# The queries' bias moved from two evacuating engines into a product on TensorE

## The chip, the cores and the metric

The kernel runs on one core of one Trainium2 chip. The metric is the device time of one execution in microseconds; of several runs the median is taken. The engines of the core are TensorE (PE; its weight loads are shown as PEld), VectorE (DVE), ScalarE (ACT), GpSimd (POOL) and SyncE (SP), and sixteen DMA engines move data.

## The reference

The input `x` has 2 sequences of 1024 tokens with 256 features, the context `ctx_1024` has 2 x 77 tokens of 256 features. The block is a gated cross-attention followed by a gated mixture of experts:

```python
q = split_heads(layernorm(x) @ q_w.T + q_b)        # 16 heads of 16 features
k = split_heads(context @ k_w.T + k_b)
v = split_heads(context @ v_w.T + v_b)
scores = einsum('bhqd,bhkd->bhqk', q, k) / sqrt(16) # masked positions are -inf
x = x + tanh(g_xattn[0]) * (softmax(scores) @ v)
# experts: 8, each 256 -> 1024 -> 256 with gelu; each token goes to its best 2
x = x + tanh(g_ffn[0]) * moe(layernorm(x))
```

`q_b` has 256 values drawn with a spread of 0.645. It is a true term of the result: it changes the scores of every query.

## The kernel before

Everything is float32 in its result, and most products are made of 16-bit parts: a value is split into a high part (rounded to float16) and a low part (the rest, in float16), and a product is the sum of high x high, high x low and low x high.

**Stages.** First a set-up: weights of keys, values and queries arrive, keys and values of the context are projected, and constants are made by GpSimd. Then come the attention steps. The 2048 tokens are 16 tiles of 128, and the loop `attention_steps` (lines 334 to 338) is written out for steps s = 0 to 23, as a software pipeline. In step s, TensorE makes the queries of tile s, the scores of tile s-1, the transposed probabilities and the context sum of tile s-3 and the expert logits of tile s-5; ScalarE and VectorE evacuate all of this and also convert the experts' weights for tile s-2 into high and low parts (lines 674, 732 on ScalarE, 1358 on VectorE, 604 on GpSimd). In between, VectorE chooses experts for groups of four tiles, in small pieces that `route()` puts behind each of its larger operations. Last comes the experts' stage: 23 jobs of one or two blocks of 128 token rows.

**The queries of a tile.** ScalarE normalises the tile (line 651), TensorE transposes it (868), ScalarE writes its high part `xnT` (695) and VectorE its low part (1284). TensorE then makes the query product, 2 groups of 128 columns with 6 matmuls each (896 to 900), in the bank half `pQ`. `qT` is laid out with the feature in the partition, so the bias is one value per partition, `qb16`, which is `q_b` times 16 (line 635). ScalarE writes the high part with one operation a group (720 to 722), VectorE the low part, also one a group (1337 to 1341), with a piece of the routing behind each. `q_hi` and `q_lo` count these operations; VectorE waits for both of ScalarE's.

**Order.** Each engine runs its own program in the order written; there is no planner. Semaphores tie the engines. What waits for `q_lo` on TensorE: the transposes of the next step (852 and 868), because they overwrite the same bank, and the scores of the tile (922).

**The set-up on VectorE.** After the low part of the query weights (line 1038), it waits for the value product of TensorE and adds the value bias (1043), scales a gain (1046), and enters step 0, whose first work is line 1284; behind this, still in step 0, it makes the block-diagonal keys of sequence 0 (1216). GpSimd makes those of sequence 1 (513) on its own, as soon as the keys' low part exists. ScalarE's queue issues six small transfers at its start: both projection biases, two gains, the mask, the gate weights.

The buffer `rows` (128 partitions, 8 slots of 265 float32) holds a small integer ramp in its first slot during set-up and is otherwise unused until step 4, in which line 1300 first writes it.

## Time and profile before

| | |
|---|---|
| Median of 3 runs | 414.1 us (412.55 to 417.54) |
| The profiled execution | 412.41 us, span 410.4 us |
| TensorE busy | 350.4 us (85%) |
| VectorE busy | 268.4 us (65%) |
| ScalarE busy | 194.9 us (47%) |
| GpSimd busy | 182.5 us (44%) |
| Mean granted clock of TensorE | 0.888 |

The span runs from the first to the last instruction in the trace; the profiled execution's own time is 2.0 us longer. Shares of busy time are means over stages with different limits, so the table alone does not say which engine bounds which stage. The attention steps end and the experts' stage begins at 184 us. Durations in the rows below come from this one execution. "PEclk" in a row is the clock that TensorE was granted, as a share of 2.4 GHz; 0.5 is the lower level, 1.2 GHz. In a row of the timeline, "x12" means that twelve instructions were merged, and the time is from the first one's start to the last one's end.

### The profile page before, as it was taken

How to read it: one execution, taken by the hardware profiler on the slowest of the kernel's cores; microseconds unless marked ns; L12 is line 12 of the kernel's file. 1: busy time of each engine (PE TensorE's matmuls, PEld its weight loads, DVE VectorE, ACT ScalarE, POOL GpSimd, SP SyncE). 2: the span in 40 equal slices, each digit the busy share in tenths (PEclk: the TensorE clock that was granted, in tenths of full speed). 3: DMA queues.
4: the chain of work that ended last, by engine and by line, in shares of the span. 5: the costliest groups of instructions: out<-in, count | busy, mean ns of one | idle time of the engine just before them, and what ended most of it. 6: DMA issues, size and time to landing. Idle time of an engine off the chain costs nothing.

```text
span 410.4 us, 10136 instructions
## 1 busy us (share of the span) xinstructions
PE 350.4 (85%) x3458; PEld 311.8 (76%) x3458; DVE 268.4 (65%) x689; ACT 194.9 (47%) x363; POOL 182.5 (44%) x258
## 2 busy tenths in 40 slices
PE   2748799978978895529999999999999999999990
PEld 1537687767767695427999889999999998999980
DVE  1689688888987989589654444444455556667730
ACT  2359988869786793023333233333333333323320
POOL 7436635474884787836022333333333322253331
PEclk9969886689686886558999999999999999999996
DMA  6999993000110121246233333333322222243212
GB/s 203 330 369 341 329 322 127 15 13 15 67 67 14 41 80 65 81 120 213 55 54 54 54 54 54 54 54 54 54 44 45 46 27 33 35 69 58 28 24 26
DMA packets 31143, 38.83 MB, mean 95 GB/s; under 512 B 3435, under 2 KB 27960, under 8 KB 31096
## 3 DMA queue, kind: packets, MB, share of 16 engines
q1 hardware_dynamic: 22856, 28.38, 21.6%
q0 software_dynamic: 7248, 9.72, 13.6%
q8 instruction: 31, 0.51, 0.5%
q10 hardware_dynamic: 992, 0.09, 0.2%
q14 instruction: 16, 0.13, 0.1%
HBM read 25.28 MB, written 12.90 MB: 93 GB/s over the span
## 4 chain that ended last, share of the span: by engine, by line
PE 69%; DVE 11%; ACT 6%; issue 5%; DMA 4%; POOL 2%; SPq 1%; POOLq 0%; DVEq 0%; ACTq 0%
PE pS L983 25%; PE pP L1001 24%; PE pO L832 5%; PE pP L823 4%; PE pT L898 2%; ACT W L732 2%; DMA prob<-in_v_b 2%; POOL token_rows L536 2%; DVE mx L1268 1%; PE pS L933 1%; PE pT L868 1%; PE pO L954 1%; DVE prob L1276 1%; PE pT L954 1%; DMA out<-rows,blk_tok 1%
## 5 line engine op out<-in xcount | busy, mean ns | idle before, releaser
L619 POOL DMA_INDIRECT out<-rows,blk_tok x39 | 62.5, 1602 | 148.9 <-ACT rows L757 127.4
L1001 PE MATMUL pP<-W 128*128 x936 | 105.8, 273 | 0.0
L1001 PEld LDWEIGHTS pP<-W 128*128 128x128 f16 x936 | 91.3, 98 | 10.4
L983 PE MATMUL pS<-probT,W 128*128 128x256 f16 x768 | 88.0, 275 | 0.1
L1513 DVE CAST W<-prob 128x512 f16<-128x512 f32 x78 | 33.7, 432 | 80.5 <-PE pP L1001 73.8
L983 PEld LDWEIGHTS pS<-probT,W 128*128 x768 | 75.8, 99 | 9.8 <-issue 0.5
L746 ACT ACTIVATE prob<-pS 128x512 f32<-128x512 f32 x78 | 46.6, 597 | 53.4 <-PE pS L983 53.4
L757 ACT ACTIVATE rows<-pP,blk_w 128x256 f32<-128x256 f32 x39 | 16.8, 472 | 88.6 <-PE pP L1001 88.6
L1515 DVE TENSOR_TENSOR W<-prob,W 128x512 f16<-128x512 f32 x78 | 54.1, 694 | 2.7
L604 POOL TENSOR_TENSOR W<-W 128x256 f16<-128x256 f32 x72 | 51.3, 741 | 7.5 <-ACT W L732 7.5
L832 PE MATMUL pO<-vbd,probT 128*128 128x51 f32 (+1 forms) x320 | 45.4, 296 | 0.0
L832 PEld LDWEIGHTS pO<-vbd,probT 128*128 128x128 f32 (+1 forms) x320 | 43.9, 216 | 0.2
L536 POOL DMA_INDIRECT token_rows<-rows,sloti x32 | 34.1, 1064 | 9.2 <-issue 8.7
L823 PE MATMUL pP<-ident,prob 128*128 128x128 f32 (+1 forms) x160 | 33.2, 356 | 5.3 <-ACT probT L666 4.0
L823 PEld LDWEIGHTS pP<-ident,prob 128*128 128x128 f32 (+1 forms) x160 | 24.2, 182 | 10.6 <-ACT probT L666 6.4
L674 ACT ACTIVATE W<-W 128x1024 f16<-128x1024 f32 x32 | 31.9, 1051 | 0.0
L666 ACT ACTIVATE probT<-pP 128x512 f32<-128x512 f32 (+1 forms) x48 | 22.7, 492 | 9.2 <-PE pP L823 8.7
L1276 DVE TENSOR_TENSOR prob<-pS,mx 128x616 f32<-128x616 f32 x32 | 25.2, 794 | 0.4
L898 PE MATMUL pT<-xnT,wqs 128*128 128x128 f16 x192 | 17.9, 260 | 8.5 <-DVE xnT L1284 8.5
L713 ACT ACTIVATE prob<-prob 128x1232 f32<-128x1232 f32 x16 | 19.6, 1224 | 10.8 <-DVE prob L1276 10.8
L898 PEld LDWEIGHTS pT<-xnT,wqs 128*128 128x128 f16 x192 | 16.0, 125 | 9.6 <-DVE xnT L1284 9.6
L1268 DVE TENSOR_REDUCE mx<-pS 128x16 f32<-128x1232 f32 x16 | 22.9, 1431 | 0.0
(195 smaller groups left out, 427.8 us busy)
## 6 DMA issues: line engine op xcount, KB each, us to landing
W<-in_w SPq DMA_DIRECT2D x16, 1024.0 KB, 5.9
rows<-token_rows SPq DMA_DIRECT2D x39, 132.5 KB, 2.7
X<-in_x SPq DMA_DIRECT2D x4, 512.0 KB, 9.0
out<-X SPq DMA_DIRECT2D x16, 128.0 KB, 2.3
token_rows<-wqs SPq DMA_DIRECT2D x8, 132.5 KB
out<-rows,blk_tok POOLq DMA_INDIRECT x39, 4.2
token_rows<-rows,sloti POOLq DMA_INDIRECT x32, 2.8
prob<-in_wkT SPq DMA_DIRECT2D x1, 256.0 KB, 3.2
```

Source lines behind the costliest of these rows:

```text
L536: pool.indirect_dma_start(out=xs[:, :], out_offset=bass.IndirectOffsetOnAxis(ap=sloti[:, g % 2, c, k:k + 1], axis=0), in_=rows[:, g % 2 * ...
L604: ins = pool.tensor_tensor(W[:, j * 2 + c, 1, n:n + PIECE], Wf[:, j * 2 + c + AHEAD, n:n + PIECE], W[:, j * 2 + c, 0, n:n + PIECE], ALU.su ...
L619: pool.indirect_dma_start(out=out[:, :], out_offset=bass.IndirectOffsetOnAxis(ap=blk_tok[:, n:n + 1], axis=0), in_=yb[:, i % 2, h, :], in_ ...
L674: act.activation(W[:, j * 2 + c, 0, :], Wf[:, j * 2 + c + AHEAD, :], ACT.Copy, scale=WSCALE).then_inc(w_hi, 1)
L746: act.activation(hid[:, n % NS, :], hbank[n % NS][:, 0:512], ACT.Gelu_apprx_tanh, scale=1.0 / WSCALE).then_inc(h_act, 1)
L823: mm = pe.transpose(pP[0:n, r % 2, (c - 4 * r) * P:(c - 4 * r + 1) * P], prob[:, ap, c * P:c * P + n], ident[:, :])
L832: mm = pe.matmul(pO[:, head0[c] * VW:(head0[c] + CH) * VW], probT[0:n, c * P:(c + 1) * P], vbd[0:n, at(b), c, :].rearrange("p o n -> p (o ...
L898: mm = pe.matmul(pQ[:, g * P:(g + 1) * P], wqs[:, ws, k, g * P:(g + 1) * P], xnT[:, a, xp, k, :], start=(n == 0), stop=(n == 3 * KD - 1))
L983: mm = pe.matmul(hbank[s % NS][:, m * w:(m + 1) * w], w1c, xT[:, xp, k, :], start=(n == 0), stop=(n == 3 * KD - 1))
L1001: mm = pe.matmul(ybank[i % 2][:, h * D:(h + 1) * D], hidS[:, s % NS, hp, m * w + h * P:m * w + (h + 1) * P], We[:, at(e), 2 + f // (KF // ...
L1513: dve.tensor_copy(hidS[:, n, 0, :], hid[:, n, :]).then_inc(h_hi, 1)
L1515: dve.tensor_tensor(hidS[:, n, 1, :], hid[:, n, :], hidS[:, n, 0, :], ALU.subtract).then_inc(h_lo, 1)
```

## The change

`q_b` is no longer a value per partition. It arrives as one row of 256 values copied to 96 partitions (`qrest`, which lies in slots 2 and 3 of `rows`). VectorE multiplies it by 16/32 and splits it into three bfloat16 parts in `qrow`: partitions 0 to 31 hold the high part, 32 to 63 the rest's high part, 64 to 95 what is then left. A product of these 96 rows with a matrix of ones adds all rows up, so each part counts 32 times, and the sum is the bias, the same for each token. This product (96 rows, 128 columns) is issued ahead of the six matmuls of each group, as the first of its accumulation. The seven operations that make the parts stand on VectorE between lines 1038 and 1043.

The product in `pQ` then already has the bias. ScalarE writes the high part of both groups in one operation, VectorE the low part in one, and both pieces of the routing come behind it. `q_hi` and `q_lo` count tiles. On ScalarE's queue the transfer of `qb` goes, and one for `qrest` comes behind the mask's. The operation that made `qb16` goes.

```diff
--- before.py
+++ after.py
@@ -158,11 +158,11 @@
         pairm = sb("pairm", [P, 2, 1], F32)
         chunkm = sb("chunkm", [P, NC, CH], F32)
         maskrow = sb("maskrow", [P, B, 1, LK], BF16)
-        qb = sb("qb", [P, NG], F32)
-        qb16 = sb("qb16", [P, NG], F32)
+        qrow = sb("qrow", [3 * 32, D], BF16)
         kb = sb("kb", [P, NG], F32)
         gains = sb("gains", [P, 4], F32)
         gffn = sb("gffn", [P, 1], F32)
+        qrest = rows[0:3 * 32, 2:4, 0:D]
         iota_i = rows[:, :, :].rearrange("p a d -> p (a d)")[:, 0:2 * NU].bitcast(I32).rearrange("p (s j) -> p s j", s=2)
         stat1 = xn2T[:, :, :].rearrange("p a d -> p (a d)")[:, 0:NT * 6].rearrange("p (t s) -> p t s", t=NT)
         mv1 = sb("mv1", [P, NT, 2], F32)
@@ -240,6 +240,8 @@
         head_made = sem("head_made")
         pair_made = sem("pair_made")
         tanh_done = sem("tanh_done")
+        qb_in = sem("qb_in")
+        qb_part = sem("qb_part")
         qb_done = sem("qb_done")
         wq_hi = sem("wq_hi")
         wq_lo = sem("wq_lo")
@@ -623,16 +625,15 @@
 
         @block.scalar
         def _(act):
-            act.dma_start(qb[:, :], q_b).then_inc(small_in, 16)
             act.dma_start(kb[:, :], k_b).then_inc(small_in, 16)
             act.dma_start(gains[:, 0:1], g_xattn.rearrange("(o d) -> o d", o=1).broadcast_to([P, 1])).then_inc(gains_in, 16)
             act.dma_start(gains[:, 1:2], g_ffn.rearrange("(o d) -> o d", o=1).broadcast_to([P, 1])).then_inc(gains_in, 16)
             act.dma_start(maski[:, :, :], mask.rearrange("(o b) k -> o b k", o=1).broadcast_to([P, B, LK])).then_inc(mask_in, 16)
+            act.dma_start(qrest[:, 0, :], q_b.rearrange("(o d) -> o d", o=1).broadcast_to([3 * 32, D])).then_inc(qb_in, 16)
             act.dma_start(gate[:, :, :], gate_w.rearrange("(k p) e -> p k e", p=P)).then_inc(gate_in, 16)
             act.wait_ge(gains_in, 32)
             act.activation(gains[:, 2:4], gains[:, 0:2], ACT.Tanh).then_inc(tanh_done, 1)
-            act.wait_ge(small_in, 32)
-            act.activation(qb16[:, :], qb[:, :], ACT.Copy, scale=QSCALE).then_inc(qb_done, 1)
+            act.wait_ge(small_in, 16)
             for g in range(NG):
                 act.wait_ge(k_ps, 1)
                 act.activation(kTf[:, g, :], pK[:, g * B * LK:(g + 1) * B * LK], ACT.Identity,
@@ -641,7 +642,6 @@
             act.activation(kTs[:, 0, :, :], kTf[:, :, :], ACT.Copy).then_inc(kT_hi, 1)
             act.wait_ge(wq_in, 16)
             act.activation(wqs[:, 0, :, :], wq[:, :, :], ACT.Copy, scale=QSCALE).then_inc(wq_hi, 1)
-            act.wait_ge(qb_done, 1)
 
             def normalise(t):
 
@@ -717,9 +717,7 @@
                     act.wait_ge(q_ps, t + 1)
                     if some(t - 1):
                         act.wait_ge(s_ps, t - 1)
-                    for g in range(NG):
-                        act.activation(qT[:, a, 0, g, :], pQ[:, g * P:(g + 1) * P], ACT.Identity,
-                                       bias=qb16[:, g:g + 1]).then_inc(q_hi, 1)
+                    act.activation(qT[:, a, 0, :, :], pQ.rearrange("p (g n) -> p g n", g=NG), ACT.Copy).then_inc(q_hi, 1)
                 if live(s + 1):
                     normalise(s + 1)
                 if grp is not None and grp < NT // GT - 2 and u == 1:
@@ -846,8 +844,8 @@
                     pe.wait_ge(xn2_ready, t + 1)
 
                     pe.wait_ge(xnT_lo, min(s, NT) if isinstance(s, int) else s)
-                    if some(NG * min(s, NT) if isinstance(s, int) else NG * s):
-                        pe.wait_ge(q_lo, NG * min(s, NT) if isinstance(s, int) else NG * s)
+                    if some(min(s, NT) if isinstance(s, int) else s):
+                        pe.wait_ge(q_lo, min(s, NT) if isinstance(s, int) else s)
                     for k in range(KD):
                         mm = pe.transpose(pT[:, k * P:(k + 1) * P], rows[:, r, k * P:(k + 1) * P], ident[:, :])
                     mm.then_inc(xn2T_ps, 1)
@@ -862,8 +860,8 @@
 
                     if some(t):
                         pe.wait_ge(xnT_lo, t)
-                    if some(NG * t):
-                        pe.wait_ge(q_lo, NG * t)
+                    if some(t):
+                        pe.wait_ge(q_lo, t)
                     for k in range(KD):
                         mm = pe.transpose(pT[:, k * P:(k + 1) * P], xn[:, a, k * P:(k + 1) * P], ident[:, :])
                     mm.then_inc(xnT_ps, 1)
@@ -892,11 +890,16 @@
                 t, a = s, u % 2
                 if live(t):
                     pe.wait_ge(xnT_lo, t + 1)
+                    if isinstance(t, int) and t == 0:
+                        pe.wait_ge(qb_done, 2)
+                        pe.wait_ge(const_made, CONSTS)
                     for g in range(NG):
+                        pe.matmul(pQ[:, g * P:(g + 1) * P], qrow[:, g * P:(g + 1) * P], ones[0:3 * 32, :],
+                                  start=True, stop=False)
                         for n, (ws, k, xp) in enumerate([(ws, k, xp) for k in range(KD)
                                                          for ws, xp in ((0, 0), (0, 1), (1, 0))]):
                             mm = pe.matmul(pQ[:, g * P:(g + 1) * P], wqs[:, ws, k, g * P:(g + 1) * P],
-                                           xnT[:, a, xp, k, :], start=(n == 0), stop=(n == 3 * KD - 1))
+                                           xnT[:, a, xp, k, :], start=False, stop=(n == 3 * KD - 1))
                     mm.then_inc(q_ps, 1)
                 if s == 0:
                     values_spread()
@@ -919,7 +922,7 @@
                     if isinstance(t, int) and t == 0:
                         pe.wait_ge(kbd_done, B * NG * 2)
                         pe.wait_ge(mask_done, 1)
-                    pe.wait_ge(q_lo, NG * (t + 1))
+                    pe.wait_ge(q_lo, t + 1)
 
                     if some(t * 2):
                         pe.wait_ge(shift_done, t * 2)
@@ -1037,6 +1040,20 @@
             dve.wait_ge(wq_hi, 1)
             dve.scalar_tensor_tensor(out=wqs[:, 1, :, :], in0=wq[:, :, :], scalar=QSCALE, in1=wqs[:, 0, :, :],
                                      op0=ALU.mult, op1=ALU.subtract).then_inc(wq_lo, 1)
+
+            dve.wait_ge(qb_in, 16)
+            dve.tensor_scalar(qrest[:, 0, :], qrest[:, 0, :], QSCALE / 32, None, ALU.mult).then_inc(qb_part, 1)
+            dve.wait_ge(qb_part, 1)
+            dve.tensor_copy(qrow[:, :], qrest[:, 0, :]).then_inc(qb_part, 1)
+            dve.wait_ge(qb_part, 2)
+            dve.tensor_tensor(qrest[:, 1, :], qrest[:, 0, :], qrow[:, :], ALU.subtract).then_inc(qb_part, 1)
+            dve.wait_ge(qb_part, 3)
+            dve.tensor_copy(qrow[32:64, :], qrest[32:64, 1, :]).then_inc(qb_done, 1)
+            dve.tensor_copy(qrow[64:96, :], qrest[64:96, 1, :]).then_inc(qb_part, 1)
+            dve.wait_ge(qb_part, 4)
+            dve.tensor_tensor(qrest[64:96, 0, :], qrest[64:96, 1, :], qrow[64:96, :], ALU.subtract).then_inc(qb_part, 1)
+            dve.wait_ge(qb_part, 5)
+            dve.tensor_copy(qrow[64:96, :], qrest[64:96, 0, :]).then_inc(qb_done, 1)
             dve.wait_ge(v_ps, 1)
             dve.wait_ge(const_made, CONSTS)
             for b in range(B):
@@ -1045,7 +1062,6 @@
             dve.wait_ge(tanh_done, 1)
             dve.tensor_scalar(gffn[:, :], gains[:, 3:4], 1.0 / WSCALE, None, ALU.mult).then_inc(final_done, 1)
             dve.wait_ge(final_done, 1)
-            dve.wait_ge(qb_done, 1)
 
             SELECT = 11
             SHARE = 14
@@ -1333,12 +1349,11 @@
                     block_diagonal_keys()
                 t, a = s, u % 2
                 if live(t):
-                    dve.wait_ge(q_hi, NG * (t + 1))
-                    for g in range(NG):
-                        dve.scalar_tensor_tensor(out=qT[:, a, 1, g, :], in0=pQ[:, g * P:(g + 1) * P],
-                                                 scalar=qb16[:, g:g + 1], in1=qT[:, a, 0, g, :],
-                                                 op0=ALU.add, op1=ALU.subtract).then_inc(q_lo, 1)
-                        route()
+                    dve.wait_ge(q_hi, t + 1)
+                    dve.tensor_tensor(qT[:, a, 1, :, :], pQ.rearrange("p (g n) -> p g n", g=NG), qT[:, a, 0, :, :],
+                                      ALU.subtract).then_inc(q_lo, 1)
+                    route()
+                    route()
                 t = s - 5
                 if live(t):
                     dve.wait_ge(logit_ps, t + 1)
@@ -1545,7 +1560,7 @@
         "g_xattn": laid(inputs["g_xattn"]),
         "g_ffn": laid(inputs["g_ffn"]),
         "wqT": laid(np.asarray(inputs["L0_xattn_q_w"]).T[:, order]),
-        "q_b": laid(np.asarray(inputs["L0_xattn_q_b"])[order].reshape(-1, P).T),
+        "q_b": laid(np.asarray(inputs["L0_xattn_q_b"])[order]),
         "wkT": laid(np.asarray(inputs["L0_xattn_k_w"]).T[:, order]),
         "k_b": laid(np.asarray(inputs["L0_xattn_k_b"])[order].reshape(-1, P).T),
         "wvT": laid(np.asarray(inputs["L0_xattn_v_w"]).T),
```

## Rows read from the trace of the kernel before

**Rows 1.** Windows of two attention steps and of the experts' stage; the first line names the columns.

```profile
core 0: us, PE busy (x) PEld busy (x) DVE busy (x) ACT busy (x) POOL busy (x), PEclk, DMA share, GB/s
31.49:38.30 6.81, 5.45 (x74) 4.68 (x72) 6.50 (x14) 6.79 (x13) 3.88 (x6) 1.00 0.96 323
63.38:71.58 8.20, 7.83 (x74) 7.29 (x74) 6.98 (x15) 6.38 (x13) 3.54 (x7) 0.63 0.26 88
184.00:410.40 226.40, 215.26 (x2114) 194.50 (x2114) 121.87 (x275) 72.86 (x140) 69.34 (x46) 0.97 0.31 55
```

**Rows 2.** Chain that ended last, its start: start us, us, engine, tile, line.

```profile
15.02 0.44 DVE xnT L1284
...
15.51 0.84 PE pT L898 x12
```

**Rows 3.** Timeline of the start: start us, us, engine, line, operation, idle time before it.

```profile
2.71 0.45 ACTq L630 DMA_DIRECT2D probT<-in_mask  x1
...
11.05 0.63 ACT L643 ACTIVATE wqs<-prob 128x512 f16<-128x512 f32 x1 [1.84 <-DMA prob<-in_wqT]
...
11.71 0.69 DVE L1038 SCALAR_TENSOR_TENSOR wqs<-prob,wqs 128x512 f16<-128x512 f32 x1 [0.90 <-ACT wqs L643]
...
12.81 1.64 POOL L513 TENSOR_TENSOR kbd<-prob,pairm 128x154 f16<-128x154 f16 x4
...
14.10 0.75 DVE L1043 TENSOR_TENSOR probT<-pS,prob 77x256 f32<-77x256 f32 x2 [1.70 <-PE pS L791]
```

**Rows 4.** Single lines of VectorE: durations in ns, minimum, median, maximum; first and last start.

```profile
L1300 DVE TENSOR_SCALAR rows<-X,mv,rstd x16: 383/406/808, 41.5 to 172.5; 128x256 f32<-128x256 f32 x16
...
L1284 DVE TENSOR_TENSOR xnT<-pT,xnT x16: 414/423/425, 15.0 to 140.4; 128x256 f16<-128x256 f32 x16
```

**Rows 5.** Costliest groups on the page: busy us, mean ns, idle before.

```profile
L1513 DVE CAST W<-prob 128x512 f16<-128x512 f32 x78 | 33.7, 432 | 80.5 <-PE pP L1001 73.8
```

**Rows 6.** DMA issues: count, KB each, us to landing.

```profile
probT<-in_mask ACTq DMA_DIRECT2D x1, 77.0 KB, 7.4
```

**Rows 7.** Timeline of the step from 32 us, ScalarE and VectorE.

```profile
32.58 0.38 ACT L695 ACTIVATE xnT<-pT 128x256 f16<-128x256 f32 x1
32.85 2.00 ACT L674 ACTIVATE W<-W 128x1024 f16<-128x1024 f32 x2
...
33.67 0.41 DVE L1284 TENSOR_TENSOR xnT<-pT,xnT 128x256 f16<-128x256 f32 x1
34.00 0.79 DVE L1276 TENSOR_TENSOR prob<-pS,mx 128x616 f32<-128x616 f32 x1
...
34.83 1.23 ACT L713 ACTIVATE prob<-prob 128x1232 f32<-128x1232 f32 x1
...
35.97 0.61 ACT L721 ACTIVATE qT<-pT,qb 128x128 f16<-128x128 f32 x2
...
36.46 0.60 ACT L651 ACTIVATE xn<-X,shift,rstd 128x256 f32<-128x256 f32 x1
...
36.67 0.58 DVE L1338 SCALAR_TENSOR_TENSOR qT<-pT,qb,qT 128x128 f16<-128x128 f32 x2
...
37.16 1.22 DVE L1358 SCALAR_TENSOR_TENSOR W<-W 128x1024 f16<-128x1024 f32 x1
```

**Rows 8.** Chain that ended last, the query product and its evacuation in later steps.

```profile
34.60 0.67 PE pT L898 x12
...
51.54 1.28 PE pT L898 x12
...
60.65 0.36 ACT qT L721
...
98.18 0.26 DVE qT L1338
...
140.84 1.46 PE pT L898 x12
```

**Rows 9.** Timeline at 27 us: the query product of step 2 and TensorE's idle time.

```profile
27.37 1.46 PE L898 MATMUL pT<-xnT,wqs 128*128 128x128 f16 x12 [4.90 <-DVE xnT L1284]
```


## The prediction

> **What bounds the kernel now.** I read the windows first, to part the kernel into stages and to see which engine fills them; then the chain that ended last, for the pieces that carry the end; then the timeline around each line that the diff touches, because only there can one see whether an operation is waited for. [rows 1] The experts' stage, from 184 us to the end, takes 226 us, has TensorE busy for 215 of them, and holds nothing that the change touches. So everything is decided in the 184 us before, in the attention steps (one for each of 16 tiles of 128 queries, numbered 0 to 15). Two such steps stand in [rows 1]. In the first (31.49 to 38.30, 6.81 us) ScalarE is busy for 6.79 us and VectorE for 6.50, while TensorE at the full level (2.4 GHz) has 1.4 us to spare. In the second (63.38 to 71.58, 8.20 us) the granted clock is 0.63, mostly the lower level (1.2 GHz), and TensorE is the full engine with 7.83 us. The change takes work off the two engines that bound the first kind and adds work to the one that bounds the second.
>
> **Part one: the start.** In the chain VectorE makes the low part of tile 0's input (L1284, 15.02), which releases the first query product (L898, 15.51) [rows 2]; ahead of it on VectorE stands the adding of the value bias (L1043, 14.10) [rows 3]. Before L1043 VectorE idles 1.70 us, from the end of L1038 at 12.40, and waits for TensorE's value product [rows 3]. The change puts seven dependent operations just there, ahead of L1043. What they cost beyond 1.70 us goes whole into the path, for from there the chain has VectorE and TensorE by turns without a gap, to the first exponential at 28 us.
>
> Their durations: one product with a constant over 96x256, nearest L1300 (128x256, float32, both ends in SBUF), 0.41 us median [rows 4]. Two differences over 256 columns, nearest L1284 (128x256, 0.42) [rows 4]. Four casts of 256 columns: a cast of 512 took 0.432 [rows 5]; with the shortest L1300 of 256 columns (0.38) as the upper bound and half the 512-column cast (0.22) as the lower, I take 0.30, and 0.23 for the one cast that follows another without waiting. Sum 0.41 + 2 x 0.42 + 3 x 0.30 + 0.23 = 2.4 us, and some 0.03 us for each of six handovers: 2.6 us. With the casts at 0.22 and no handovers it would be 2.2, the lower bound.
>
> Two things may be added. From 12.81 GpSimd has four products of the block-diagonal keys, 1.64 us, at the same time as these operations [rows 3]. L1300 shows what such company does: 0.38 us at its least, 0.81 at its most [rows 4]. Between nothing and all of 1.6 us I take 0.4, one collision of the size seen. The Trainium skill has a rule for this (SBUF — State Buffer, "Who interferes with whom"): VectorE's float32 copies and scalar products, and its operations with two SBUF inputs, share a port pair with GpSimd, and whoever comes second waits for the whole instruction. By that rule all seven operations can be held up, and the sum would take the 1.6 us; the doubled L1300 agrees with it, the undoubled ones (median 0.41) show that one operation seldom pays.
>
> The second is the transfer: the bias is now fetched as 96 rows of 1 KB instead of 1 KB in all, from ScalarE's queue directly behind the mask, whose transfer took 7.4 us [rows 6] from its issue at 2.71 [rows 3]. It should be there by 11, before VectorE wants it at 12.4. But it shares the DMA engines with the query weights, for which L643 and so L1038 wait. 96 KB at 323 GB/s (the first window of [rows 1]) are 0.3 us; between nothing and that I take 0.2. So the chain is 2.6 + 0.4 + 0.2 = 3.2 us and the path grows by 3.2 - 1.7 = **1.5 us**, bounds 0.5 (2.2 - 1.7) and 2.8 (2.6 + 1.6 + 0.3 - 1.7).
>
> On ScalarE's queue one issue (qb) and one small operation (L635) go. Cost and gain nothing: what covers them is ScalarE's idle time of 1.84 us before L643, where it waits for the query weights [rows 3] (without that cover they would be worth 0.6 us), and GpSimd's key products aren't waited for until the first scores. The wait for qb_done and const_made on TensorE at step 0 comes behind xnT_lo, which VectorE signals after the whole chain, so it adds nothing.
>
> **Part two: two operations become one.** On ScalarE the pair L721 holds the engine from 35.97 to 36.46, 0.49 us; one evacuation of 128x256 from the same bank, L695, holds it from 32.58 to 32.85, 0.27 [rows 7]. Gain 0.21 to 0.22 a step. On VectorE the pair L1338 holds it from 36.67 to 37.16, 0.49, and L1284, the very operation that replaces it, from 33.67 to 34.00, 0.33 [rows 7]. Gain 0.16. From the product's end to q_lo the way shrinks from about 0.62 + 0.61 to 0.38 + 0.42 us, and the transposes L852 that wait for q_lo can start sooner; behind them TensorE waits for ScalarE's probT in the steps where it waits at all, so I count nothing for it.
>
> Where is it worth something? The chain holds L721 in six steps (2, 3, 4, 6, 8, 12; the one of step 6 is [rows 8]) and L1338 in three (1, 10, 14; that of 10 is [rows 8]). In 2 to 4 both engines are full, so VectorE's 0.16 limits: -0.48. In 6, 8 and 12: 3 x -0.21 = -0.63. The three of VectorE: -0.48. In the other steps the saved time becomes idle time. Together **-1.6 us**.
>
> **Part three: two more matmuls a step.** Twelve matmuls of 128 columns take 0.67 us at the full clock (step 3, 0.056 each) and 1.28 at the lower (step 5, 0.107) [rows 8]. The bias product has 128 columns as well; 96 or 128 rows should not matter. So 0.11 or 0.21 us a step. On the path with it: step 0 at the full clock, and steps 5, 7, 8, 11 and 15 at the lower (first and last in [rows 8]): 0.11 + 5 x 0.21 = **+1.2 us**. In steps 3 and 4 the chain shows it too, but ScalarE's next operation comes at 35.97 when the exponential (L713, from 34.83, 1.23 us) ends, not when the product does [rows 7]: nothing. Elsewhere TensorE's own idle time hides it; were it gone everywhere, 16 steps would cost up to 3.4 us.
>
> **Sum:** +1.5 - 1.6 + 1.2 = +1.1 us, one part in 400. Against the profiled execution, 412.4 us (span 410.4 and 2.0 around it), that is 413.5. The median of the three runs shown is 414.1, the lowest 412.55; on the median it would be 415.2. Two of four executions lie at 412.4 to 412.6, so I put the number between: **414.5 us**.
>
> **The rivals.** A, *faster*: the two evacuating engines bound every step and TensorE's matmuls are hidden. For it: 6.79 of 6.81 us of ScalarE [rows 1]. Against: the second window, and chain pieces of five steps at the lower clock. Price: 16 x -0.21 and a start of 0.9 us: -2.5, so 409.9 to 411.6 us (from the profile, from the median). Chance 0.20.
>
> B, *slower*: VectorE's bias chain at the start. Its place is 12.4 us, its price is all collisions and the longer transfer (+2.8), and with it half the steps find the product on the path (8 x 0.21 = 1.7) while the shorter pair ends in other waits: +4.5, so 417 to 418.6 us. For it: GpSimd's 1.64 us stand right in its way [rows 3]. Against: most of L1300 isn't slowed. It decides early: parts two and three together give 0.4, so the kernel is slower at all once the chain takes over 2.1 us. Each microsecond by which the bias landed after 12.4 would add one; to be slower by 2% (8.3 us) it would have to land 4 us late. Chance 0.16.
>
> C, *the clock*: after TensorE has idled for 4.90 us the product of step 2 runs at the lower level (12 matmuls in 1.46 us, [rows 9]); full-clock and lower-clock steps differ by 8.20 - 6.81 = 1.4 us [rows 1]. A few steps may swap their level because everything moves by a microsecond. Three steps: 4.2 us either way, so 410 to 411 or 418 to 419. The Trainium skill (TensorE: Matmul & The Clock Gate, Part 1) says that being busy releases the clock and being idle takes it back; by that rule two more matmuls a step lean to the faster side, a longer start to the slower. Nothing in the trace says which. Chance 0.12, evenly.
>
> D, *it doesn't do what it says*: one operation of 256 columns costs as much as two. L695 and L1284 speak plainly against it [rows 7]. +2.7 us, 415 to 417. Chance 0.03. The forecast, within about 2 us of its sum, keeps 0.49.
>
> **Range.** From C's and most of A's lower side to B: 410.5 to 419.0. A measurement of this kernel can tell some 2%, 8.3 us, from no change. Only C with six steps, or B with a transfer far later than the mask's, would get there: faster 0.03, within 2% 0.93, slower 0.04.
>
> **What would show it.** The bias chain between L1038 and L1043 takes near 3.2 us, and the first query product starts near 17.0 instead of 15.5. The one operation that replaces L721 takes 0.38 us, that for L1338 0.42, fourteen matmuls 0.78 or 1.5 us. A step bounded by ScalarE is 6.6 us instead of 6.8, one at the lower clock 8.4 instead of 8.2. The experts' stage starts near 185 and takes 226 us as before. The prediction is wrong if the start moves by under 0.5 or over 3 us, if the experts' stage changes its length, or if the granted clock of the attention steps shows another pattern of levels whose steps outweigh the three parts.

## The result, and the profile after

The changed kernel takes 419.16 us (median of 10 executions, 415.09 to 420.91), the kernel before in the same comparison 414.01 us (10 executions, 412.55 to 418.92). The ratio is 1.0135, 95% interval 1.0098 to 1.0172: slower by 1.35%, more than it is uncertain, and less than 2%. The forecast was 414.5 with a range to 419.0.

The kernel before has its times in two heaps: of its 139 executions in this study 83 lie at 409 to 417 us, median 413.7, and 56 above, median 418.5. The ratios leave out what is over 1.5% above a kernel's fastest, which cuts near the border of the heaps, so medians of all executions and the number over 417 us stand beside them. In this first comparison only 2 of its 10 were over 417; against the median of all 139, 415.3, the changed kernel is 3.8 us slower, not 5.1.

The profiled execution took 417.69 us, span 415.6 (before: 412.4 and 410.4). As before, I read windows first. The cuts are at the first and the sixteenth row maximum (`mx<-pS`, VectorE), which mark the first and last attention steps. Columns: window, its length, busy time of each engine with its number of operations, granted clock, share of the DMA engines, GB/s. The kernel before:

```profile
0.00:24.74 24.74, 11.76 (x94) 8.75 (x94) 12.76 (x53) 9.04 (x19) 15.17 (x69) 1.00 0.87 285
24.74:155.36 130.62, 110.30 (x1170) 96.93 (x1170) 112.05 (x268) 107.09 (x194) 80.37 (x118) 0.79 0.38 130
155.36:410.40 255.04, 228.38 (x2194) 206.13 (x2194) 143.54 (x372) 78.80 (x151) 87.01 (x72) 0.93 0.30 58
```

The changed kernel:

```profile
0.00:31.01 31.01, 16.41 (x98) 12.72 (x98) 15.27 (x59) 8.26 (x16) 15.87 (x69) 1.00 0.86 285
31.01:160.21 129.20, 108.96 (x1198) 95.48 (x1198) 110.44 (x253) 103.88 (x180) 79.90 (x118) 0.84 0.34 119
160.21:415.60 255.39, 229.13 (x2194) 206.46 (x2194) 143.49 (x372) 78.93 (x151) 86.89 (x72) 0.92 0.30 58
```

The start grew by 6.27 us, the fifteen steps behind it shrank by 1.42, the rest grew by 0.35. All of the loss lies ahead of the first row maximum. There, only four more matmuls were issued (98 against 94), yet TensorE was busy for 4.65 us longer. The timeline of the changed kernel tells why (columns: start, duration, engine, line, operation, and in brackets the idle time before it and what ended it; rows without bearing on the argument are left out):

```profile
11.76 3.69 PE L789 MATMUL pS<-prob,probT 128*77 128x256 f32 x8 [3.47 <-DMA prob<-in_v_b]
...
12.48 0.63 ACT L644 ACTIVATE wqs<-prob 128x512 f16<-128x512 f32 x1 [2.92 <-DMA prob<-in_wqT]
13.14 0.69 DVE L1041 SCALAR_TENSOR_TENSOR wqs<-prob,wqs 128x512 f16<-128x512 f32 x1 [1.17 <-ACT wqs L644]
13.75 0.28 DVE L1045 TENSOR_SCALAR rows<-rows 96x256 f32<-96x256 f32 x1
14.07 0.29 DVE L1047 CAST qrow<-rows 96x256 bf16<-96x256 f32 x1
14.38 1.92 POOL L515 TENSOR_TENSOR kbd<-prob,pairm 128x154 f16<-128x154 f16 x4
14.39 0.71 DVE L1049 TENSOR_TENSOR rows<-rows,qrow 96x256 f32<-96x256 f32 x1
15.13 0.42 DVE L1051 CAST qrow<-rows 32x256 bf16<-32x256 f32 x1
15.25 0.63 PE L866 MATMUL pT<-ident,xn 128*128 128x128 f32 x2
15.58 0.42 DVE L1052 CAST qrow<-rows 32x256 bf16<-32x256 f32 x1
16.04 0.55 DVE L1054 TENSOR_TENSOR rows<-rows,qrow 32x256 f32<-32x256 f32 x1
16.62 0.28 DVE L1056 CAST qrow<-rows 32x256 bf16<-32x256 f32 x1
16.94 0.75 DVE L1060 TENSOR_TENSOR probT<-pS,prob 77x256 f32<-77x256 f32 x2
...
18.26 0.29 PE L897 MATMUL pT<-ones,qrow 96*128 96x128 bf16 x1 [2.38 <-DVE xnT L1300]
...
19.73 4.54 PE L805 MATMUL pP<-probT 77*128 77x102 f32 x20
...
31.01 1.41 DVE L1284 TENSOR_REDUCE mx<-pS 128x16 f32<-128x1232 f32 x1
```

In the kernel before the same twenty matmuls took 2.43 us:

```profile
10.37 3.70 PE L791 MATMUL pS<-prob,probT 128*77 128x256 f32 x8 [3.25 <-DMA prob<-in_v_b]
...
13.86 0.61 PE L868 MATMUL pT<-ident,xn 128*128 128x128 f32 x2
...
16.18 2.43 PE L807 MATMUL pP<-probT 77*128 77x102 f32 x20
...
18.45 0.39 PE L868 MATMUL pT<-ident,xn 128*128 128x128 f32 x2
```

Three things are to be seen. The query weights' conversion (L644), which waits for them to land, starts 1.43 us later than in [rows 3]. From the end of L1041 at 13.83 to the bias addition at 16.94 the chain took 3.11 us, of which 1.70 were idle before: +1.41. So the first query product starts at 18.26 instead of 15.51 (−0.1 on the rest of the way). And from its start to the first row maximum it now takes 12.75 us, where it took 9.23: +3.5, with the matmuls there at nearly twice their duration (4.54 against 2.43 us for the twenty), that is at the lower level. TensorE had idled 2.38 us ahead of the product, before it had idled 1.03. The sum is 1.43 + 1.41 − 0.1 + 3.5 = 6.3 us.

The rows ahead of the gap matter as well: TensorE came into it at the lower level in both kernels. The eight matmuls of the value product (L791, L789) took 0.63 us each in both, where the same matmul took 0.38 us (median) in `small_early_fill` (below), which had the full level there; the two transposes of tile 0 took 0.61 and 0.63 us, where those of tile 1 took 0.39 at the full level (18.45). So in the kernel before the level rose at the end of the transposes or behind them, ahead of the first query product, and in the changed kernel that product still ran at the lower one. In 16 of the 18 profiles of this study the value product ran at the lower level. Whether the level stays low through a long gap or rises in it and falls again can't be read from durations, for no matmul runs there.

The two merged operations are what was forecast (columns: count, shortest/median/longest in ns, first and last start):

```profile
L1353 DVE TENSOR_TENSOR qT<-pT,qT x16: 391/393/425, 20.4 to 149.5; 128x256 f16<-128x256 f32 x16
L720 ACT ACTIVATE qT<-pT x16: 366/384/385, 20.0 to 148.4; 128x256 f16<-128x256 f32 x16
```

### The profile page after: what moved, and what is told of

It is laid out like the page before. It is cut to its first block, busy times and chain, and to the rows that moved or that the text cites. A ratio compares the mean times of both kernels' runs of the same rounds, so it can differ in the third digit from the quotient of the medians.

```text
span 415.6 us, 10175 instructions
## 1 busy us (share of the span) xinstructions
PE 354.5 (85%) x3490; PEld 314.7 (76%) x3490; DVE 269.2 (65%) x680; ACT 191.1 (46%) x346; POOL 182.7 (44%) x258
## 3 DMA queue, kind: packets, MB, share of 16 engines
q0 software_dynamic: 7248, 9.72, 13.2%
## 4 chain that ended last, share of the span: by engine, by line
PE 66%; DVE 13%; ACT 6%; issue 5%; DMA 4%; POOL 2%; SPq 1%; POOLq 0%; DVEq 0%; ACTq 0%
PE pS L986 25%; PE pP L1004 24%; PE pO L830 4%; PE pP L821 3%; DMA prob<-in_wqT 2%; PE pT L901 2%; DVE mx L1284 2%; ACT W L730 2%; POOL token_rows L538 2%; DVE prob L1292 1%; PE pS L936 1%; PE pO L957 1%; PE pP L805 1%; PE pT L866 1%; ACT W L674 1%
## 5 line engine op out<-in xcount | busy, mean ns | idle before, releaser
L606 POOL TENSOR_TENSOR W<-W 128x256 f16<-128x256 f32 x72 | 49.1, 712 | 6.3 <-ACT W L730 6.3
L821 PE MATMUL pP<-ident,prob 128*128 128x128 f32 (+1 forms) x160 | 30.0, 331 | 7.6 <-ACT probT L666 5.7
L821 PEld LDWEIGHTS pP<-ident,prob 128*128 128x128 f32 (+1 forms) x160 | 21.7, 168 | 13.4 <-ACT probT L666 8.8
L901 PE MATMUL pT<-xnT,wqs 128*128 128x128 f16 x192 | 20.5, 272 | 0.0
L550 POOL TENSOR_SCALAR ve<-mv 128x1 f32<-128x1 f32 x16 | 4.1, 258 | 37.2 <-DVE mv L1344 37.1
```

What stands on the lines that cost most here:

```text
L606: ins = pool.tensor_tensor(W[:, j * 2 + c, 1, n:n + PIECE], Wf[:, j * 2 + c + AHEAD, n:n + PIECE], W[:, j * 2 + c, 0, n:n + PIECE], ALU.su ...
L821: mm = pe.transpose(pP[0:n, r % 2, (c - 4 * r) * P:(c - 4 * r + 1) * P], prob[:, ap, c * P:c * P + n], ident[:, :])
```

## Experiments

Theory S: the loss is the start's, in three parts: the transfer of 96 rows holds up the query weights by about 1 us, the chain costs 1.4 us beyond the idle time, and behind the longer gap TensorE runs at the lower level for two steps, 3.5 us. Rival P: the steps lose it (two matmuls more in each). Rival L: it is the lower level alone, which any execution may draw, and the change has no part in it. In the tables a gap is TensorE's idle time before the first query product, "way" the time from that product to the first row maximum; both and the level are the profiled execution's.

**First set: the change in halves.**

`start_only`: the kernel before with the transfer (of another bias, the same 96 rows) and the seven operations; nothing uses them.

```diff
+            act.dma_start(qrest[:, 0, :], v_b.rearrange("(o d) -> o d", o=1).broadcast_to([3 * 32, D])).then_inc(qb_in, 16)
...
+            dve.wait_ge(qb_in, 16)
...
+            dve.tensor_copy(qrow[64:96, :], qrest[64:96, 0, :]).then_inc(qb_row_done, 1)
             dve.wait_ge(v_ps, 1)
```

> The kernel before with the start of the change alone: a transfer of the same 96 rows of 1 KB (of the value bias's row) at the place where the change has it, and the seven operations of VectorE on it ahead of L1043; nobody uses their result, and the steps are as before. Theory S (the loss lies in the start: transfer, chain, and TensorE falling to its lower level in the gap that the chain opens): 418 to 420 us, the first row maximum near 30 us instead of 24.7, and the 20 matmuls of L807 in 4.5 us instead of 2.4. Theory P (the two matmuls a step cost the time, the start little, as forecast): 415.5 us at most, first maximum near 26.2, L807 in 2.4 us.

`steps_only`: the changed kernel without both; the bias row holds zeros, so the queries' bias is left out.

```diff
+            pool.memset(qrow[:, :], 0.0).then_inc(const_made, 1)
...
-            act.dma_start(qrest[:, 0, :], q_b.rearrange("(o d) -> o d", o=1).broadcast_to([3 * 32, D])).then_inc(qb_in, 16)
...
-            dve.wait_ge(qb_in, 16)
...
-            dve.tensor_copy(qrow[64:96, :], qrest[64:96, 0, :]).then_inc(qb_done, 1)
```

> The changed kernel without the transfer and without the seven operations: the 96 rows are zeros, so the bias is left out; the two matmuls a step and the single evacuations stay. Theory S: 412.5 to 414 us, the first row maximum near 24.7 us. Theory P: 417 us or more, first maximum near 25.

`early_chain`: the changed kernel with the transfer first on ScalarE's queue and the seven operations first on VectorE, ahead of tile 0's statistics.

```diff
+            act.dma_start(qrest[:, 0, :], q_b.rearrange("(o d) -> o d", o=1).broadcast_to([3 * 32, D])).then_inc(qb_in, 16)
             act.dma_start(kb[:, :], k_b).then_inc(small_in, 16)
...
-            statistics(0)
...
             dve.wait_ge(qb_in, 16)
...
             dve.tensor_copy(qrow[64:96, :], qrest[64:96, 0, :]).then_inc(qb_done, 1)
+            statistics(0)
```

> The changed kernel with the bias's transfer first on ScalarE's queue and the seven operations first on VectorE, which has nothing to do there until the first quarter of the input lands at 8.7 to 9.9 us. Theory S: the start is as before, 412.5 to 414.5 us, first row maximum at 24.7 to 26. If the 96 KB themselves hold up the weights behind them, the first product on TensorE comes later by 0.3 to 1.2 us and the maximum at 26 to 27. Theory P: 418 us or more.

`fill_after`: the changed kernel with 40 matmuls of constants into an unused bank, between tile 0's transposes and its query product, in the gap where TensorE waits for VectorE.

```diff
                     mm.then_inc(xnT_ps, 1)
+                    if isinstance(t, int) and t == 0:
+                        pe.wait_ge(const_made, CONSTS)
+                        for _ in range(40):
+                            pe.matmul(pP[:, 1, 0:P], ones[:, :], ones[:, :], start=True, stop=True)
```

> The changed kernel with 40 matmuls of 128 columns on constants (their result is overwritten) on TensorE behind tile 0's transposes, to fill the gap in which TensorE waits for VectorE's chain. Theory S with the clock as its larger part: the first query product runs at 0.056 us a matmul and the 20 matmuls behind it in 2.4 us instead of 4.5; 415.5 to 417 us, first maximum near 28. If the clock level does not come from that gap, the durations stay at the double and the time at 419.

Measured, with the kernel before at 415.99 in this set (29 executions, 13 over 417):

| | median us (n) | over 417 | ratio, interval | gap | level | way |
|---|---|---|---|---|---|---|
| start_only | 419.60 (6) | 5 | 1.0112, 1.0048 to 1.0176 | 3.25 | lower | 12.72 |
| steps_only | 417.58 (12) | 7 | 1.0047, 0.9996 to 1.0097 | 1.01 | lower | 12.74 |
| early_chain | 413.44 (12) | 1 | 0.9964, 0.9931 to 0.9997 | 1.06 | full | 9.05 |
| fill_after | 415.57 (12) | 2 | 1.0035, 1.0000 to 1.0069 | filled | full | 9.03 |

The start alone brings the whole loss, with the steps as before, so P fails. `early_chain` has every operation of the change and wins it all back. Its timeline:

```profile
5.16 0.29 DVE L1036 TENSOR_SCALAR rows<-rows 96x256 f32<-96x256 f32 x1 [5.16 <-DMA rows<-in_q_b]
...
7.39 0.30 DVE L1047 CAST qrow<-rows 32x256 bf16<-32x256 f32 x1
...
17.05 0.23 PE L897 MATMUL pT<-ones,qrow 96*128 96x128 bf16 x1 [1.06 <-DVE xnT L1300]
...
17.85 2.43 PE L805 MATMUL pP<-probT 77*128 77x102 f32 x20
...
26.10 1.42 DVE L1284 TENSOR_REDUCE mx<-pS 128x16 f32<-128x1232 f32 x1
```

The chain is over at 7.7 us, in time that VectorE idled; the weights' conversion still starts late (L644 at 12.67); the gap is 1.06 us again and the level full. In `fill_after` the chain stays where the change has it, and only the gap is filled:

```profile
15.47 3.44 PE L871 MATMUL pP<-ones 128*128 128x128 bf16 x40
...
19.54 2.43 PE L805 MATMUL pP<-probT 77*128 77x102 f32 x20
...
27.78 1.42 DVE L1288 TENSOR_REDUCE mx<-pS 128x16 f32<-128x1232 f32 x1
```

Work that computes nothing makes the kernel 3.6 us faster (419.16 to 415.57, in different sets), and the twenty matmuls take 2.43 us again, though the product starts 0.5 us later (18.75). The forty themselves took 0.086 us each, between the 0.056 and 0.107 us of 128 columns at the two levels [rows 8]: by this reading the level rose while they ran. So the level is a cause of its own, and what TensorE does in the gap has a part in it. `start_only`, `early_chain` and `fill_after` came as expected by S. But `steps_only`, expected at 412.5 to 414 us, came at 417.58: with neither chain nor transfer it ran at the lower level as well in its profiled execution (first product at 15.79, first maximum at 28.53), and its executions part into 412.9 to 414.4 (5) and 417.5 to 419.2 (7). L holds in part: the level can be the lower one without the change.

**Second set: the transfer and the chain apart, and both moved.**

`transfer_only`: `start_only` without the seven operations; the line of its transfer is the only one added that does anything.

> The kernel before with the 96 rows of 1 KB fetched at the place where the change fetches them, and nothing else: nobody reads them. If the 96 KB hold up the weights, ScalarE's L643 on the query weights starts at 12.3 to 12.7 us instead of 11.05, the first query product near 16.7, and the time is 1 to 2 us over before. If the later landing was chance, L643 starts near 11.1 and the time is that of before.

`chain_only`: `start_only` without the transfer; the seven operations work on zeros.

```diff
+            pool.memset(qrest[:, 0, :], 0.0).then_inc(qb_in, 16)
```

> The kernel before with the seven operations alone at their place, on rows that GpSimd has set to zero; no transfer, and nobody reads the result. By the forecast's own sum the chain takes 3.0 us and moves the first query product by 1.3 us, to 16.8. Theory S: the gap on TensorE between tile 0's transposes and that product is 2.4 us, so the product runs at the lower level in nearly all executions: 418 us. If the gap did nothing to the clock: 415 us on the scale where before is at 414.

`small_early`: the changed kernel with three transfers of one row (rows 0, 32, 64; zeros elsewhere), fourth to sixth on ScalarE's queue, a factor of QSCALE instead of QSCALE / 32, and the chain first on VectorE.

```diff
+            act.wait_ge(qb_zero, 1)
+            for i in range(3):
+                act.dma_start(qrest[32 * i:32 * i + 1, 0, :], q_b.rearrange("(o d) -> o d", o=1)).then_inc(qb_in, 16)
```

> The changed kernel with three transfers of one row (3 KB; the other 93 rows are zeros set by GpSimd, the factor is 16 instead of 16/32) and the seven operations first on VectorE. The start should be that of before: L644 at 11.1 to 11.3 us, first query product at 15.7. What stays are the parts in the steps, -0.4 us by the forecast, and the chance of the clock in the 1 us gap, which before has as well: 411.5 to 414 us, ratio 0.990 to 1.000.

`small_early_fill`: the same with the filler of `fill_after`, but 18 matmuls (`range(18)`).

> As small_early, with 18 matmuls on constants behind tile 0's transposes, about the 1 us of the gap. If the gap decides the level at the start, the first product is at the full level in every execution and the spread between executions shrinks at its upper end: 411 to 412.5 us, ratio 0.985 to 0.995. If not, it equals small_early.

Measured, with the kernel before at 416.18 (30 executions, 12 over 417):

| | median us (n) | over 417 | ratio, interval | gap | level | way |
|---|---|---|---|---|---|---|
| transfer_only | 417.80 (6) | 4 | 0.9897, 0.9787 to 1.0008 | 1.03 | lower | 12.74 |
| chain_only | 418.53 (12) | 11 | 1.0118, 1.0077 to 1.0160 | 2.12 | lower | 12.75 |
| small_early | 418.60 (12) | 11 | 1.0068, 1.0023 to 1.0112 | 1.01 | lower | 12.74 |
| small_early_fill | 417.54 (12) | 7 | 1.0082, 1.0035 to 1.0130 | filled | lower, then full | 10.32 |

`transfer_only` can't be read by its ratio, for of its six executions one took 409.04 us and the next 413.95. Its weights' conversion starts at 11.75 us, between the two expectations (12.3 to 12.7, 11.1), and its first query product at 15.40 and not near 16.7. Its profile shows a gap of 1.03 us, as in the kernel before, and the other level:

```profile
11.75 0.63 ACT L649 ACTIVATE wqs<-prob 128x512 f16<-128x512 f32 x1 [3.34 <-DMA prob<-in_wqT]
...
15.40 1.46 PE L904 MATMUL pT<-xnT,wqs 128*128 128x128 f16 x12 [1.03 <-DVE xnT L1290]
...
16.65 4.54 PE L813 MATMUL pP<-probT 77*128 77x102 f32 x20
```

`chain_only` gives the loss without any transfer: the chain makes the gap 2.12 us, and 11 of 12 executions are over 417. Both early variants missed their forecasts by far: 418.60 us where 411.5 to 414 were expected, 417.54 where 411 to 412.5 were. They were put badly: the chain could start only when the bias landed, at 8.50 us in `small_early`, so the statistics of tile 0 waited for it (11.04 instead of 8.7 us), and TensorE idled 3.53 us ahead of tile 0's transposes too.

```profile
11.04 1.41 DVE L1034 BATCH_NORM_STATS2 xn2T<-X 128x6 f32<-128x256 f32 x4
...
16.13 0.66 PE L870 MATMUL pT<-ident,xn 128*128 128x128 f32 x2 [3.53 <-ACT xn L655]
```

What they could say of the transfer's size is lost with that, and so is most of what they could say of a gap of 1 us. In `small_early_fill` TensorE came at the full level: most of the value product at 0.38 us a matmul, then 4.43 us of idle time, then the transposes in 0.41 us. The 18 matmuls didn't hold that level: the product behind them ran at the lower one, and the twenty matmuls took 3.00 us, in part at each.

**Third set: is the level a thing of the kernel before too?**

`fill_before`: the kernel before with 18 matmuls in the gap.

> The kernel before with 18 matmuls on constants behind tile 0's transposes, about the 1 us in which TensorE waits for VectorE. The kernel before came at 409 to 414.5 us in about half of its executions here and at 416 to 420 in the other half. If the halves differ by TensorE's level in the first steps and that gap decides it, most executions fall into the lower group: median near 412.5, ratio 0.985 to 0.993. If the halves have another cause, it is as before, ratio 0.998 to 1.003.

`fill_steps`: `steps_only` with the 18.

> The changed kernel without transfer and without VectorE's seven operations (bias left out), with the same 18 matmuls. Beside fill_before it shows what the parts in the steps are worth at the same start: by the forecast -0.4 us (two evacuations saved -1.6, two matmuls a step +1.2). If the two matmuls cost in every step, up to +3.4 us over fill_before.

`small_first`: `small_early` with its three transfers first on the queue.

> As small_early, but the three rows of the bias are the first transfers on ScalarE's queue, ahead of the keys' bias. In small_early they came fourth to sixth, landed at 8.3 us, and the seven operations then held up the input's statistics (11.0 instead of 8.7 us). Here they should land near 4.5 to 5.5 us, the seven operations end before 8.5, the statistics start at 8.7 and the first query product near 15.6: 412 to 416 us, the level of the first steps falling either way as in the kernel before.

`small_first_fill`: the same with the 18.

> As small_first with 18 matmuls on constants behind tile 0's transposes. If transfer, chain and the level at the start were the whole loss, this is the best version: first query product near 15.6 at the full level, 410.5 to 412.5 us, ratio 0.980 to 0.990, and at most 0.4 us from fill_before.

Measured, with the kernel before at 417.43 (35 executions, 19 over 417):

| | median us (n) | over 417 | ratio, interval | gap | level | way |
|---|---|---|---|---|---|---|
| fill_before | 416.18 (12) | 2, none over 417.4 | 0.9991, 0.9946 to 1.0037 | filled | full | 9.33 |
| fill_steps | 414.76 (12) | 2 | 1.0024, 0.9972 to 1.0075 | filled | full | 9.05 |
| small_first | 417.31 (12) | 6 | 1.0022, 0.9954 to 1.0089 | 1.00 | lower | 12.2 |
| small_first_fill | 413.47 (12) | 0 | 0.9978, 0.9936 to 1.0019 | filled | full | 9.04 |

`fill_before` missed its forecast (412.5 us, ratio 0.985 to 0.993). The upper heap is gone, none of its executions is over 417.4, but they don't lie in the lower heap either, whose median in this set is 412.9. In its profile the 18 matmuls took 2.13 us, 0.118 each, so they ran at the lower level; with them the level was full for the steps, but the query product started only at 17.16, 0.75 us after the end of the operation that released it (16.41). For the kernel before, the filler thus gains nothing that the ratio can show. `fill_steps` came 1.4 us under `fill_before`, where −0.4 was forecast, in ranges of 11 and 4 us.

The pair `small_first` and `small_first_fill` differs in the filler alone. The second came 1 us above its forecast of 410.5 to 412.5, the first above its 412 to 416. Without it:

```profile
15.25 0.23 PE L901 MATMUL pT<-ones,qrow 96*128 96x128 bf16 x1 [1.00 <-DVE xnT L1304]
...
16.20 4.54 PE L809 MATMUL pP<-probT 77*128 77x102 f32 x20
...
27.48 1.41 DVE L1288 TENSOR_REDUCE mx<-pS 128x16 f32<-128x1232 f32 x1
```

and with it:

```profile
16.09 0.22 PE L905 MATMUL pT<-ones,qrow 96*128 96x128 bf16 x1
...
16.88 2.43 PE L809 MATMUL pP<-probT 77*128 77x102 f32 x20
...
25.13 1.41 DVE L1292 TENSOR_REDUCE mx<-pS 128x16 f32<-128x1232 f32 x1
```

The product starts 0.84 us later and the first maximum comes 2.35 us earlier. Seven of twelve executions of `small_first` are at 417.0 to 418.7, of `small_first_fill` none is over 414.8. Behind a gap of 1 us TensorE thus comes out at either level; behind a filled one it was at the full level in eight of nine profiles, `small_early_fill` being the ninth.

**Fourth set: what stays open of the chain, of the merged operations and of a later gap.** `chain_fill` is `chain_only` with 40 matmuls in the gap. `merge_fill` is `fill_steps` without the two bias products of each step (32 in all). `small_first_fill10` has 10 matmuls instead of 18. `fill_both` is that with 76 more in step 2, where TensorE idles 4.9 us [rows 9]:

```diff
+                    if t == 2:
+                        for _ in range(76):
+                            pe.matmul(pO[:, 0:P], ones[:, :], ones[:, :], start=True, stop=True)
                     pe.wait_ge(xnT_lo, t + 1)
```

> chain_only (the kernel before with the seven operations on VectorE, no transfer) with 40 matmuls on constants behind tile 0's transposes, over the whole gap that the chain opens. chain_only had its median at 418.5 us, with all but one execution above 417. If most of the chain's price is TensorE's level, the executions come at 413 to 417.5, median near 415.5, and the 20 matmuls of L813 in 2.4 us. If the price is the chain's own length, they stay at 417 to 418.5.

> fill_steps without its 32 bias matmuls: only the single evacuations are left of the change (bias left out). Beside fill_steps (median 414.8) it shows the price of the matmuls, beside fill_before (416.2) the gain of the evacuations. By the forecast 1.2 us below fill_steps and 1.6 below fill_before: 413.6 to 414.6 us. The step from the first to the second row maximum, 6.74 us before and 6.32 with the whole change, is 6.3 or less.

> small_first_fill with 10 matmuls in place of 18. With 18 the first query product came 0.4 to 0.7 us after it could have. If 10 still hold the level, median 412.9 to 413.5 us and no group of executions near 418. If 10 are too few, two groups come back, as in small_first (412 to 413 and 417 to 418.7).

> small_first_fill with 76 more matmuls on constants in step 2, where TensorE waits 4.9 us for VectorE and the query product behind it has run at the lower level in every trace. If that gap sets the level of step 2, its matmuls run at 0.056 us, the step is up to 1.5 us shorter where TensorE is on the path, and the median is 412 to 413.4 us. Since steps 2 and 3 are bounded by ScalarE and VectorE, it may be nothing: 413.5.

Measured, with the kernel before at 414.79 (35 executions, 10 over 417):

| | median us (n) | over 417 | ratio, interval | way (all full) |
|---|---|---|---|---|
| chain_fill | 415.74 (12) | 2 | 1.0059, 1.0017 to 1.0102 | 9.23 |
| merge_fill | 413.64 (12) | 0 | 1.0022, 0.9983 to 1.0060 | 8.91 |
| small_first_fill10 | 413.78 (12) | 3 | 1.0026, 0.9984 to 1.0069 | 9.05 |
| fill_both | 413.97 (12) | 0 | 1.0042, 1.0005 to 1.0080 | 9.05 |

The medians of `chain_fill` and `merge_fill` came as expected; `fill_both` and `small_first_fill10` missed by 0.5 and 0.3 us, and the latter has three executions over 417 where none was expected. `chain_only` and `chain_fill` make the cleanest pair, for both have the chain and neither the transfer. Without the filler:

```profile
17.79 1.46 PE L904 MATMUL pT<-xnT,wqs 128*128 128x128 f16 x12 [2.12 <-DVE xnT L1303]
...
19.05 4.54 PE L813 MATMUL pP<-probT 77*128 77x102 f32 x20
...
30.54 1.40 DVE L1287 TENSOR_REDUCE mx<-pS 128x16 f32<-128x1232 f32 x1
```

with it:

```profile
17.96 0.83 PE L908 MATMUL pT<-xnT,wqs 128*128 128x128 f16 x12
...
18.63 2.43 PE L813 MATMUL pP<-probT 77*128 77x102 f32 x20
...
27.19 1.41 DVE L1291 TENSOR_REDUCE mx<-pS 128x16 f32<-128x1232 f32 x1
```

3.35 us of the first maximum, 2.8 us of the median (in different sets). What is left of `chain_fill` over `fill_before` is not to be told from zero here (415.74 and 416.18). `merge_fill` and `fill_steps` differ by 1.1 us with ranges of 4 and 11 us and stand in different sets: that the 32 matmuls cost about a microsecond stays a guess. In `fill_both` the product of step 2 ran at the full level, but the next step fell instead; between its second and third row maximum

```profile
31.68:40.81 9.13, 8.67 (x70) 8.11 (x71) 6.40 (x12) 6.53 (x11) 3.74 (x6) 0.53 0.94 325
```

against `small_first_fill`, without filler in step 2:

```profile
31.45:38.79 7.34, 6.41 (x79) 5.59 (x77) 6.50 (x12) 6.87 (x13) 3.75 (x6) 0.91 1.06 380
```

The lower level was not avoided but moved one step on, and nothing was gained (413.97 against 413.78 in `small_first_fill10`, which has the same first filler).

The profiled execution of `small_first_fill10` took 418.91 us although it was at the full level from its first query product to its first maximum. Its loss lies behind the sixteenth maximum, 258.80 us where the kernel before has 255.04: TensorE waits for the token rows of the second job of the experts' stage.

```profile
196.70 0.84 PE L965 MATMUL pT<-ident,rows 128*128 128x128 f32 x4 [2.50 <-DMA rows<-token_rows]
```

`fill_steps` has the same wait (1.91 us) and 258.38 us behind its sixteenth maximum; the other sixteen profiles have 254.6 to 255.8. So the level at the start is not the only thing that parts the executions.

## Why the prediction was wrong

**What bounds the kernel: right.** The experts' stage and all else behind the sixteenth maximum changed by 0.35 us, and the attention steps and the start decided.

**Start, +1.5 with bounds 0.5 and 2.8: this term failed.** Measured +6.27. Of its parts:
- The chain, forecast at 3.0 (2.4 operations, 0.2 handovers, 0.4 GpSimd), took 3.11 us, and the 1.70 us of idle time were there to be used: right. `early_chain`, where GpSimd has only its small operations on constants, shows the operations at 2.32 us: 0.28 to 0.30 for each scaling or cast, 0.42 and 0.43 for the differences. Beside GpSimd's key products four of the seven took 0.71, 0.42, 0.42 and 0.55 instead of 0.42, 0.28, 0.30 and 0.43, all seven 2.95: 0.63 us of company, and 0.16 of handovers. The Trainium skill's rule (SBUF — State Buffer, "Who interferes with whom") agrees in direction and in that most of the operations were held up; the 1.6 us that I had put as its end were far from reached. (The chain's lower bound of 2.2 us was added up wrongly: 0.41 + 0.84 + 4 x 0.22 is 2.1.)
- The transfer, taken at 0.2 (at most 0.3): **mis-sized**. The weights' conversion started at 12.48 instead of 11.05. By itself that shows little, for its start varies: 10.95 to 12.17 us in seven profiles without the 96 rows (mean 11.46), 11.75 to 12.74 in five with them (mean 12.38), and 10.0 to 13.2 in the six with three single rows. The difference of the means, 0.9 us, is my estimate for the transfer, uncertain by over half of itself. What was wrong was to cost it by its bytes at the mean rate, and to give its range no place for the spread of the landing.
- The level of TensorE behind the gap, **left out of the sum** (put at nothing there, without a reason): +3.5 us, more than all the rest. Rival C had the mechanism and even a row for it, the lower-level product behind 4.90 us of idle time [rows 9]. It had it the wrong way round for the start, for there TensorE came into the gap at the lower level and the question was whether it rose; the value product and tile 0's transposes would have shown that before. And I placed the price in later steps, at 1.4 us each and of either sign, although the one gap that the change surely lengthens is the 1.03 us ahead of the first query product. The level that TensorE had behind this gap lasted, in all but two profiles, through the matmuls of tiles 0 and 1 up to the first maximum: that way took 8.9 to 9.3 us in the ten profiles at the full level, 12.7 in the six at the lower, and between them only the two whose level changed on the way (`small_first`, `small_early_fill`).

**Two operations become one, −1.6, and two more matmuls, +1.2: right as far as can be told.** Together −0.4. The way from the first to the sixteenth maximum is 131.35 us in the mean of six profiles with the old steps (130.6 to 132.1) and 131.17 in eleven with the new (128.7 to 133.5). The difference of −0.2 has an uncertainty of over 1 us, and the after-before pair's −1.42 is within what two profiles of the same steps differ by. Its single operations were right: 384 ns for ScalarE's one, 393 for VectorE's (forecast 0.38 and 0.42), the bias product 0.06 us at the full level and 0.11 at the lower. One step was under-sized in a way that can be seen: the first, from one row maximum to the next, took 6.7 to 6.8 us in the profiles with the old steps and 6.3 in those with the new. I had let only the lesser gain count (0.16), since both engines are full. But VectorE waits for ScalarE there:

```profile
35.85 0.42 DVE L1353 TENSOR_TENSOR qT<-pT,qT 128x256 f16<-128x256 f32 x1 [1.57 <-ACT qT L720]
...
37.33 1.43 DVE L1284 TENSOR_REDUCE mx<-pS 128x16 f32<-128x1232 f32 x1
```

so the two operations stand behind each other and both gains add: 0.21 + 0.16, measured 0.43.

**The rivals.** A (faster) did not come: the gain of the steps is small. B (slower) named the right place and a total of 417 to 418.6, close to what came, by the wrong mechanism: its price was collisions of up to 1.6 us, where 0.63 were paid, with half of the steps losing too. C had the mechanism and the size in sum (4.2 us) in the wrong place. The signs of failure named beforehand came true: the start moved by more than 3 us, and the pattern of levels changed.

**How much is the change's?** Its chain brings 1.4 us beyond the idle time, its transfer about 1 by the estimate above. The level isn't its own price alone: 56 of 139 executions of the kernel before are over 417 us (2 of 10 to 19 of 35, by the set), of the changed kernel 9 of 10. The change turned a draw of four in ten into a nearly sure loss. That the slower heap is mostly the lower level in the first steps is borne out by the profiled executions: all seven that had the lower level for all of the twenty matmuls took over 417 us, and of the ten at the full level nine took less. The tenth, `small_first_fill10` at 418.91, lost its time in the experts' stage, so there is at least one more cause. The eight filled kernels whose profile shows the full level have 0 to 3 of 12 over 417; no profile shows an execution of the kernel before itself in the slower heap. Why the heaps are 5 us apart (413.7 and 418.5) and the starts 3.5 is open. So is what decides the draw behind a gap of 1 us: `early_chain` has one of 12 over 417 with such a gap, `small_first` 6; `small_early`, with 11, has the 3.53 us of idle time ahead of the transposes besides.

**A better version.** `early_chain` is 0.36% faster than the kernel before (0.9964, 0.9931 to 0.9997). `small_first_fill`, with three single rows and the filler, has 413.47 where the kernel before had 417.43; by the ratio, 0.9978 (0.9936 to 1.0019), that isn't told from equal.

## What to carry to other kernels

When a change puts work into a wait, ask also what the engine that waits on the other side does with the longer gap: list TensorE's idle times before each burst, and price each at both levels over everything that runs until TensorE is next waited for. Work for constants belongs where its engine idles first, not where its result is wanted. A few matmuls of constants in the last gap before a TensorE-bound stretch are a cheap test of whether the level is what was lost. They are not free: in `fill_before` they kept the product waiting and won nothing that could be told. And ask what level the engine has when it enters the gap: here it was the lower one already.

## What the runs showed of the hardware

- Behind a gap of 1.0 us TensorE was profiled at either level (full: the kernel before, `early_chain`; lower: `transfer_only`, `steps_only`, `small_early`, and `small_first` after its first matmuls). Behind gaps of over 2 us it was always profiled at the lower one (`chain_only`, the changed kernel, `start_only`), and 25 of their 28 executions are over 417. The Trainium skill (TensorE: Matmul & The Clock Gate, Part 1) says that being busy releases the clock and being idle takes it back. The runs agree with the direction: TensorE, idle for the first 4 to 7 us, had the lower level for its value product in 16 of 18 profiles, and the full one behind the filler in eight of nine.
- The column of the granted clock doesn't always show it near the start. In `small_first` it reads 0.50 from 16 to 18 us, where TensorE had come from the full level. From 20 to 22 us of the changed kernel, which had not been at the full level before, it reads 1.00, while matmuls run at nearly double duration:

```profile
20.00:22.00 2.00, 2.00 (x11) 2.00 (x11) 1.61 (x5) 0.84 (x2) 0.00 (x0) 1.00 0.50 158
```

  11 matmuls in 2.00 us. In [rows 1] the column follows the durations; near the start the level is to be read from durations of matmuls of one shape (2.43 or 4.54 us for the twenty).
- Holding the level in one gap may only put off its fall: `fill_both` paid in step 3 what it saved in step 2.
- When a small transfer lands was a matter of its place in the queue more than of its size: three single rows issued fourth to sixth landed by 8.2 and 8.5 us, issued first by 4.0 to 4.7 (four kernels), and the 96 rows issued first by 5.2.
